# A two-layer decoder on one core: head of the cross-attention between the last output tiles, last denominators spread by a 0/1 product

## What was changed

In the first block, `sel` is a matrix of 0 and 1 that takes the denominator row of each head to that head's 16 rows. For the last group TensorE multiplies `OT` by it into PSUM rows 64 to 127, VectorE takes the reciprocal of the two halves from there (64 x 512 each) straight into `rden`, and scales `OTC` in two halves. Twelve of the second stage's opening tasks (`EARLY`: two transposes, four key groups, four query groups, two value groups) move into the first block: four ahead of the tiles, eight between them, their PSUM copied out by ScalarE. The tiles' normalisation goes from VectorE to GpSimd. The loads of `x1_dram` for batch 0 and of its context, the spreading of the context and the clearing of `v0r` move into the first block too; the second stage's buffers for them lie where the first stage's are already dead. The last eight stores are waited for only before the load that needs them. The value-rest groups (`vr`) of batch 0 move to steps 1 and 2 of the second block.

```diff
+    EARLY = [("x", 0, 0), ("x", 0, 1)] + [("k", 0, i) for i in range(4)]
+    EARLY += [("q", 0, 0), ("q", 0, 1), ("v", 0, 0), ("q", 1, 0), ("q", 1, 1), ("v", 0, 1)]
 # side_task
+        if h == 0 and l in (1, 2):
+            return "vr", 0, l - 1
 # first block, SyncE
-            denominators(G * B - 1)
-            inverses(G * B - 1)
+            sp.wait_ge(a_free, a_slots(UNITS))
+            sp.dma_start(ctxT_e[:, :, 0:K], t["ctxT"][0]...).then_inc(ctx_loaded, 16)
+            sp.wait_ge(pv_done, 8 * (G * B - 1))
+            for h in range(2):
+                sp.dma_start(X2_e[:, h, :, :], x1_dram[0, h * 512:(h + 1) * 512, :]...).then_inc(x2_loaded[h], 16)
+            sp.wait_ge(o_free, 2 * G * B)
+            for h in range(4):
+                sp.dma_start(OTC[64 + HD * h:64 + HD * (h + 1), (KC * B - 1) % OCN, :],
+                             OT[32 * h:32 * h + HD, 1, :]).then_inc(ot_moved, 16)
             for j in range(NT):
-                store_tile(B - 1, j)
-            sp.wait_ge(x_stored, 16 * NT * B)
+                sp.wait_ge(x_ready, 8 * (B - 1) + j + 1)
+                sp.dma_start(x1_dram[B - 1, j * P:(j + 1) * P, :], X0[:, j, :]).then_inc(last_stored, 16)
 # first block, TensorE
+            for n in range(NC):
+                pe.wait_ge(o_free, 2 * G * B - 1 + n)
+                nc.tensor.matmul(psB[64:128, n, :], sel[:, :], OT[:, 1, n * 512:(n + 1) * 512], start=True, stop=True,
+                                 tile_position=(0, 64), skip_group_check=True).then_inc(den_spread, 1)
+            for key in EARLY[0:4]:
+                early(key)
             pe.wait_ge(a_free, na.n)
...
-            pe.wait_ge(ot_scaled, KC * B)
             for j in range(NT):
                 na.up()
+                if j == 0 or j == NT // NC:
+                    pe.wait_ge(ot_scaled, KC * B + j // 4)
...
                 nc.tensor.matmul(late_tile(psA, j), OTC[:, (KC * B - 1) % OCN, j * P:(j + 1) * P], wo_a0[:, 1, :],
                                  start=False, stop=True, skip_group_check=True).then_inc(a_full, 1)
+                if 4 + j < len(EARLY):
+                    early(EARLY[4 + j])
 # first block, GpSimd
             for j in range(NT):
                 inverse_deviation(B - 1, j)
+                nc.gpsimd.tensor_scalar(X0[:, j, :], X0[:, j, :], mv[:, j, 0:1], rstd[:, j:j + 1],
+                                        ALU.subtract, ALU.mult).then_inc(x_ready, 1)
 # first block, VectorE
-            reciprocals(G * B - 1)
+            for n in range(NC):
+                dve.wait_ge(den_spread, n + 1)
+                link(nc.vector.reciprocal(rden[64:128, n * 512:(n + 1) * 512], psB[64:128, n, :]))
             dve.wait_ge(ot_moved, 64 * G * B)
-            dve.wait_ge(inv_loaded, 64 * G * B)
-            nc.vector.tensor_tensor(OTC[...], OTC[...], rden[:, :], ALU.mult).then_inc(ot_scaled, 1)
+            for n in range(NC):
+                at = slice(n * 512, (n + 1) * 512)
+                nc.vector.tensor_tensor(OTC[..., at], OTC[..., at], rden[:, at], ALU.mult).then_inc(ot_scaled, 1)
             for j in range(NT):
                 dve.wait_ge(a_full, na.up())
                 residual(late_tile(psA, j), j)
-                if j >= 2:
-                    normalise(B - 1, j - 2)
 # second block: the opening calls go on TensorE, ScalarE and VectorE; SyncE waits once
-            for s in range(2):
-                transpose_x(0, s)
-            for i in range(4):
-                project_keys(0, i)
-            for i in range(2):
-                queries(0, i)
-            project_values(0, 0)
-            project_value_rest(0, 0)
+                if h == 6:
+                    sp.wait_ge(last_stored, 16 * NT)
```

More of the change, by code:

```diff
@@ L120, in decoder_kernel, with second_buffers @@
     wv_x0 = sb("wv_x0", [P, KC, H * XD], F32, x0_weights)
+    def second_buffers(name, ctx):
+        ctxT, ctxR = sb("ctxT" + name, [P, KC, KP], F32, ctx), sb("ctxR" + name, [P, KC, 4, 32], F32, ctx)
+        wo_x0, v0r = sb("wo_x0" + name, [P, NP, D], F32, ctx), sb("v0r" + name, [P, 2, G, P], F32, ctx)
+        ptr, nmx = sb("ptr" + name, [P, 2, 512], F32, ctx), sb("nmx" + name, [P, 2, 4], F32, ctx)
+        psx, prx = sb("psx" + name, [P, 3, 4], F32, ctx), sb("prx" + name, [P, 3, 4], F32, ctx)
+        hconv, hconvb = sb("hconv" + name, [P, FH, 3], F32, ctx), sb("hconvb" + name, [P, FH], F32, ctx)
+        one, X2 = sb("one" + name, [P, 1], F32, ctx), sb("X2" + name, [P, 4, NT // 2, D], F32, ctx)
+        XT2, v0 = sb("XT2" + name, [P, KC, S], F32, ctx), sb("v0" + name, [P, 2, H * XD], F32, ctx)
+        kb, qx = sb("kb" + name, [P, 2, NP, K], F32, ctx), sb("qx" + name, [P, 2, 2, 512], F32, ctx)
+        return wo_x0, ctxT, ctxR, v0r, ptr, nmx, psx, prx, hconv, hconvb, one, X2, XT2, kb, v0, qx
+    early_stage = ExitStack()
+    (_, ctxT_e, ctxR_e, v0r_e, _, _, _, _, _, _, _, X2_e, XT2_e, kb_e, v0_e, qx_e) = second_buffers("_early", early_stage)
+    early_stage.close()
     first_stage = ExitStack()
@@ L143, in decoder_kernel @@
     asum = sb("asum", [P, 2], F32, first_stage)
+    sel = sb("sel", [P, 64], F32, first_stage)
     rs1 = sb("rs1", [P, 2], F32, first_stage)
@@ L147, in decoder_kernel @@
     W_AT = 12
+    x2_loaded = [top.enter_context(nc.semaphore(f"x_x_loaded{i}")) for i in range(2)]
+    ctx_loaded, late_scaled = top.enter_context(nc.semaphore("x_ctx_loaded")), top.enter_context(nc.semaphore("f_late_scaled"))
+    ctx_spread, v0r_cleared = top.enter_context(nc.semaphore("x_ctx_spread")), top.enter_context(nc.semaphore("x_v0r_cleared"))
+    last_stored = top.enter_context(nc.semaphore("f_last_stored"))
+    c_full, c_act = top.enter_context(nc.semaphore("x_c_full")), top.enter_context(nc.semaphore("x_c_freed_by_act"))
     def sem0(name):
@@ L168, in decoder_kernel @@
     inv_stored, inv_loaded, ot_scaled = sem0("f_inv_stored"), sem0("f_inv_loaded"), sem0("f_ot_scaled")
+    sel_made, den_spread = sem0("f_sel_made"), sem0("f_den_spread")
     var_ready, rstd_ready, x_ready, x_stored = sem0("f_var_ready"), sem0("f_rstd_ready"), sem0("f_x_ready"), sem0("f_x_stored")
@@ L225, in late_tile, with queries_task, out_task, values_task @@
         return ps[:, j % 4 // 2, at:at + D]
+    NU = B * NC * G
+    NM = 4 * NU
+    HALVES = B * NC
+    def queries_task(m):
+        return ("q", m // 4 + 1, m % 4) if m % 4 < 2 and 2 <= m // 4 + 1 < NU else None
+    def out_task(m):
+        o = m // 4 - G - 1
+        return ("o", o) if m % 4 == 2 and 0 <= o else None
+    def values_task(m):
+        return m // 4 - 1 if m % 4 == 3 and m >= 4 else None
+    def side_task(m):
+        h, l = m // 16, m % 16
+        b, n = h // NC, h % NC
+        if l in (4, 5) and h + 1 < HALVES:
+            return "x", h + 1, l - 4
+        if h == 0 and l in (1, 2):
+            return "vr", 0, l - 1
+        if n == 0 and l in (0, 1) and b:
+            return "vr" if l else "v", b, 1
+        if n == 1 and b + 1 < B and l in (0, 1, 8, 9):
+            return "k", b + 1, (0, 1, 8, 9).index(l)
+        if n == 1 and b + 1 < B and l in (12, 13):
+            return "vr" if l == 13 else "v", b + 1, 0
+        return None
@@ new lines, in decoder_kernel, with first_step, chunk_from, spread_from @@
+    STRIDE = 8 // SPILL
+    def first_step(f):
+        return 32 * f + 61
+    def chunk_from(m, n):
+        for f in range(SPILL):
+            c, r = divmod(m - n - first_step(f), STRIDE)
+            if r == 0 and 0 <= c < FH:
+                return FH * f + c
+        return None
+    def spread_from(m, n):
+        for f in range(SPILL + 1):
+            if m - n == first_step(f):
+                return f
+        return None
+    def row_tasks(m, part):
+        out = []
+        if part == 0 and chunk_from(m, 1) is not None:
+            out.append(("h", chunk_from(m, 1), 1))
+        if part == 1 and spread_from(m, -2) is not None:
+            out += [("tq", spread_from(m, -2), 0), ("tq", spread_from(m, -2), 1)]
+        if part == 1 and spread_from(m, -1) is not None:
+            out.append(("fi", spread_from(m, -1), 0))
+        if part == 1 and spread_from(m, 0) is not None:
+            out.append(("fi", spread_from(m, 0), 1))
+        if part == 1 and chunk_from(m, 0) is not None:
+            out.append(("h", chunk_from(m, 0), 0))
+        if part == 1 and spread_from(m, 40) is not None and spread_from(m, 40) < SPILL - 1:
+            out += [("ym", spread_from(m, 40), 0), ("ym", spread_from(m, 40), 1)]
+        return out
@@ new lines, in decoder_kernel, with number_slot @@
+    EARLY = [("x", 0, 0), ("x", 0, 1)] + [("k", 0, i) for i in range(4)]
+    EARLY += [("q", 0, 0), ("q", 0, 1), ("v", 0, 0), ("q", 1, 0), ("q", 1, 1), ("v", 0, 1)]
+    C_SLOT, C_FREED, C_OWNER = {}, {}, []
+    def number_slot(key):
+        C_SLOT[key] = len(C_OWNER) + 1
+        C_OWNER.append("dve" if key[0] in ("o", "vr", "h", "ym") else "act")
+        C_FREED[key] = C_OWNER.count(C_OWNER[-1])
+    for key in EARLY:
+        number_slot(key)
```

(166 more changed lines are left out.)

## The program it belongs to

```python
# layer 0, self-attention (causal), residual, layer norm
q, k, v = split(x @ w_in.T + b_in);  attn = softmax(q * 16**-0.5 @ k.T + causal)
x = layernorm(x + ((attn @ v) @ w_out.T + b_out))
# layer 0, cross-attention, residual, layer norm
q = x @ Wq.T + bq;  k = ctx @ Wk.T + bk;  v = ctx @ Wv.T + bv
x = layernorm(x + (softmax(q @ k.T / 8) @ v) @ Wo.T + bo)
# then a quantised feed-forward layer, and a second decoder layer
```

## Where the time went without the edit

| | |
|---|---|
| time, median of 3 runs | 2307.2 us (2304.66 to 2307.98) |
| profiled execution: its time, its span | 2305.3 us, 2303.5 us |
| PE, DVE, ACT, POOL busy | 87%, 62%, 52%, 32% of the span |
| granted TensorE clock, mean of the span | 0.952 |
| granted clock in 710-723, 723-741, 741-757 us | 1.00, 0.89, 0.61 |
| granted clock in 757-767, 767-779, 790-800 us | 0.50, 0.97, 0.66 |
| PE busy in 723-741 (18 us), 741-757 (16 us), 757-767 (10 us) | 7.79, 7.03, 3.57 us |

### One profiled run, no edit

One profiled execution on the slowest core, in us unless ns is written; L12 is line 12 of the kernel. 1 busy time (PEld: TensorE's weight loads), 2 busy tenths in 40 slices (PEclk: granted clock), 3 DMA queues, 4 the chain that ended last, 5 costly groups with the idle time before them and its releaser, 6 DMA issues. The chain is left out here.

```text
span 2303.5 us, 32739 instructions
## 1 busy us (share of the span) xinstructions
PE 1997.3 (87%) x11274; PEld 1117.9 (49%) x11274; DVE 1437.4 (62%) x2698; ACT 1205.6 (52%) x2758; POOL 726.2 (32%) x1040
## 2 busy tenths in 40 slices
PE   6899999999896699999999886979899967798886
PEld 3344444444342455565555554656566643344444
DVE  5665675676772465656888975576744344567645
ACT  2355655655554375566877760758532324364352
POOL 4261221220000200212553551585652322343323
PEclk8899999999999799999999998989999978899898
DMA  7536444444511200001011105100011256554421
GB/s 157 119 64 150 93 85 90 90 84 76 77 49 29 77 1 8 29 26 38 35 53 44 44 35 189 42 8 28 9 33 50 63 119 119 122 105 94 81 63 39
DMA packets 134470, 156.56 MB, mean 68 GB/s; under 512 B 38445, under 2 KB 104881, under 8 KB 134210
## 3 DMA queue, kind: packets, MB, share of 16 engines
q1 hardware_dynamic: 134306, 154.48, 29.4%
HBM read 99.16 MB, written 46.86 MB: 63 GB/s over the span
## 5 line engine op out<-in xcount | busy, mean ns | idle before, releaser
L733 DVE TENSOR_REDUCE negm_sb<-psA 128x1 f32<-128x640 f32 (+6 forms) x352 | 351.1, 1026 | 182.0 <-PE psA L407 175.6
L545 ACT ACTIVATE pbuf_sb<-psB 128x512 f32<-128x512 f32 (+1 forms) x608 | 329.7, 573 | 227.1 <-PE psB L419 198.6
L1273 ACT ACTIVATE pw_sb<-psA,nmx_sb 128x154 f32<-128x154 f32 x512 | 192.3, 390 | 133.5 <-DVE nmx_sb L1418 133.5
L416 PE MATMUL psB<-qst_sb,kst_sb 99*128 99x512 bf16 (+3 forms) x768 | 234.4, 334 | 19.8 <-issue 7.8
L405 PE MATMUL psA<-kst_sb,qst_sb 96*128 96x512 bf16 (+3 forms) x768 | 195.2, 330 | 7.6 <-DVE negm_sb L733 5.7
L1418 DVE TENSOR_REDUCE nmx_sb<-psA 128x4 f32<-128x616 f32 x128 | 101.9, 796 | 124.9 <-PE psA L1042 124.5
L433 PE MATMUL psO<-pbuf_sb,V_sb 128*32 128x512 f32 (+3 forms) x1536 | 162.6, 503 | 4.4 <-ACT OT_sb L531 2.2
L416 PEld LDWEIGHTS psB<-qst_sb,kst_sb 99*128 99x128 bf16 x768 | 74.9, 98 | 181.0 <-ACT pbuf_sb L545 128.1
L2950 DVE TENSOR_REDUCE negm_sb<-psA 128x2 f32<-128x320 f32 x256 | 115.7, 480 | 66.6 <-PE psA L2713 65.2
L2833 ACT ACTIVATE pb_sb<-psB 128x512 f32<-128x512 f32 x160 | 93.4, 601 | 119.4 <-PE psB L2723 114.3
L2713 PE MATMUL psA<-kst_sb,qst_sb 97*128 97x160 bf16 x512 | 82.9, 250 | 45.5 <-DVE negm_sb L2950 39.6
(11 more groups left out here) (306 smaller groups left out, 4213.9 us busy)
## 6 DMA issues: line engine op xcount, KB each, us to landing
qst_sb<-parts_dram SPq DMA_DIRECT2D x192, 128.0 KB, 4.7
parts_dram<-parts_sb SPq DMA_DIRECT2D x32, 384.0 KB, 2.6
kst_sb<-parts_dram SPq DMA_DIRECT2D x96, 128.0 KB, 7.7
OTC_sb<-OT_sb SPq DMA_DIRECT2D x128, 64.0 KB, 6.1
rden_sb<-dens_dram SPq DMA_DIRECT2D x128, 64.0 KB, 2.2
x_dram<-X_sb SPq DMA_DIRECT2D x64, 128.0 KB, 1.7
y_dram<-yw_sb SPq DMA_DIRECT2D x16, 512.0 KB, 2.8
Y_sb<-y_dram SPq DMA_DIRECT2D x16, 512.0 KB, 9.0
```

The source lines that it names most:

```text
L416: last = nc.tensor.matmul(psB[:, k, at:at + hi - lo], kst[0:MAX_ROWS, gg % 3, h, i * P:(i + 1) * P], qst[0:MAX_ROWS, gg % 3, h, lo:hi], st ...
L545: nc.scalar.activation(pbuf[:, key % 2, heads[0]:heads[-1] + 1, lo:hi], psB[:, (nb.n - 1) % 2, 0:len(heads) * (hi - lo)] .rearrange("p (h ...
L733: nc.vector.tensor_reduce(out=negm[:, gg % 2, heads[0]:heads[-1] + 1, j], in_=psA[:, (na.n - 1) % 2, :].rearrange("p (h n) -> p h n", h=le ...
L1273: last = nc.scalar.activation(pw[:, m % 2, h, :], psA[:, m % 2, at:at + K], ACT.Exp, bias=nmx[:, m % 2, h:h + 1], accum_out=psx[:, m % 3, ...
```

## Timing with the edit

Faster: a run takes 0.73% less time than it did.

| | before | after |
|---|---|---|
| time, median (range) | 2305.93 us (2302.74 to 2307.98, 4 runs) | 2288.61 us (2284.95 to 2293.3, 4 runs) |
| ratio | | 0.9927, 95% interval 0.9905 to 0.995 |
| profiled execution: time, span | 2305.3, 2303.5 us | 2293.3, 2291.5 us |
| mean granted TensorE clock | 0.952 | 0.954 |

The change is faster by 17.3 us in the medians. The profiled execution is the slowest of the four after the change, so its span differs by 12.0 only; where the difference arises is read from the order in time.

A forecast was written before the change was run, and what follows sets the result against it. The prediction took a chain, not a full engine, to bound the kernel where the change acts. First scores 20.4 us earlier plus 2 us from lighter first steps, the rest only shifting, gave 2285 us, range 2276 to 2294.

The forecast's parts named there:

- Denominators: End of the first block: two reciprocals replace the DRAM round trip, TensorE reaches the scaled values at about 738.7, 2.4 us won.
- Tiles: First block's eight output tiles: with opening products between them TensorE, no longer VectorE, sets the pace, 14.3 us to the last.
- First scores 20.4 us earlier: Start of the second block: block ends at 757, first scores at 757.4 instead of 777.79, 20.4 us won.
- First steps of the cross-attention lighter by 2 us: First two steps, 4.36 us each while also holding a query and a value group, should give back 2 us more.
- What follows shifts as it stands: Everything after the first two cross-attention steps only moves earlier, with no further gain or loss.
- Rival: the clock stays at half and the gain is eaten: Later cross-attention steps still wait for GpSimd and loads at half clock; about 2312 us; no separate chance given.
- the GpSimd term: End of the first block's last tile: GpSimd's deviation and normalisation were put at 1.6 us.

## Looking back

### Why the prediction was right in its sum and wrong in a step

The main cause of the gain is the head of the cross-attention: its opening products (transposes, keys, queries, values) no longer stand between the end of the first block and the first scores, but lie ahead of and between the first block's output tiles. Before the change, TensorE worked 25 of the 49 us between the last value product of the first stage and the first scores of the next; after it, 25 of 31 us, with more products in them and the granted clock at 1.00 instead of 0.61 in the tiles. In the traces 14.4 us of products and 4.1 us of waiting for the load of the rows went out of the way to the first scores, and the tiles grew by 4.7. With the head, its early loads and GpSimd's normalisation alone, and the last denominators by DRAM as before, the kernel took 2295.5 us beside 2310.3 before on the same chip, 14.8 less; with the denominators by the 0/1 product alone it took 2302.5, 7.8 less, of which its trace places 3.4. The whole change took 2288.6 beside 2305.9, in other runs: 17.3 us less, where 2285 had been forecast from 2307 (22 less).

- *Denominators: two reciprocals of 3.4 us each instead of a round trip through DRAM, 2.4 us won.* They took 6.76 us together, and the first scaled half was ready 8.6 us after the start of the last `OT` copy, as forecast. The gain was 3.6 us, because TensorE, which had been forecast to get there only after 10.0 us, came after 8.8: behind the products by `sel` its own first tasks took 7.0 us and not 8.2. The two transposes among them took 1.09 us at a granted clock of 1.00; in the kernel before they had taken 1.97 at 0.50. The Trainium skill, in "VectorE: DVE Perf Modes", section "First, the fixed hardware budget", says that the reciprocal runs an iterative divide, with a repeat count of 8; the trace agrees in kind, with 3.36 us for a reciprocal over 512 columns beside 0.69 for a multiplication over 512.
- *Tiles: TensorE paces them, 14.3 us from the first product to the last.* That stretch took 13.7 us (739.79 to 753.49), but the pace of the block's end was not TensorE's. **This is the step that failed.** GpSimd's last deviation and normalisation had been put at 1.6 us, some 0.7 of it for the normalisation; the normalisation took 1.24 us a tile and all of GpSimd's work 2.31 us, more than TensorE's 2.15, so GpSimd fell behind tile by tile and ended 4.9 us after VectorE. With the normalisation put back on VectorE, where it takes 0.4 us, the first scores came 27.2 us after the start of the last `OT` copy instead of 30.6, and the kernel took 2283.9 us beside 2310.3: ratio 0.9884 (0.9867 to 0.9902), where the whole change has 0.9927 (0.9905 to 0.995). The Trainium skill, in "GPSIMD Engine Reference", section 4.1 "Engine selection", sends elementwise work to VectorE, but calls GpSimd's one-input operations roughly line-rate. The first agrees with the trace; for this operation, a subtraction and a multiplication with two per-row operands, the measured 1.24 us against 0.4 decides against the second.
- *First scores 20.4 us earlier.* They came 18.5 earlier relative to the start of the last `OT` copy: 1.2 us better in the denominators, 3.1 worse in GpSimd's tiles.
- *First steps of the cross-attention lighter by 2 us.* They gave 3.1: the stretch from the first to the last scores fell from 588.2 to 585.1 us, and to 582.9 with the normalisation on VectorE, where TensorE idled 2.5 us and not 5.8 ahead of it; its first sixteen score records took 1.37 us there and 2.42 in the whole change.
- *What follows shifts as it stands.* So it did through the cross-attention: its first normalisation moved from 871.3 to 852.0 and its last from 1401.4 to 1382.1, 19.3 us both. The fourth block did not keep it: from its first scores to the end it took 456.0 us in the profiled execution instead of 448.7. Five other traces, with the head or without, show 445.7 to 452.3 there; that execution was the slowest of four, and what lengthened it is not shown.
- *Rival: the clock stays at half and the gain is eaten.* It did not come true. The granted clock, 0.61 and 0.50 in the tiles and the gap before, was 1.00 in the tiles after, where TensorE was busy for all of 16.0 us. The Trainium skill, in "TensorE: Matmul & The Clock Gate", Part 1, describes half rate as the default that activity lifts; the trace agrees: after 5.8 us without work the granted clock was 0.58 in the mean of the first 5.3 us of scores.

Local terms of 21.6 us (18.5 and 3.1) stand against 22.4 forecast: the GpSimd term was offset by better denominators and steps, so that the sum came out so close is in part luck. Of the 4.3 us between 21.6 and the 17.3 of the medians nothing was traced to the change. Fetching the context and the rows in the last group as well, while the second stage still fetched them and waited for them as before, cost nothing that could be measured (ratio 0.9998, 0.9981 to 1.0014).

### What to carry to other kernels

At the seam of two stages, look for work of the next stage that needs nothing of the last results, and put it where the engine idles for them; here TensorE's busy time stayed near 25 us though more products lay in it, as they stood inside waits that were there anyway and the granted clock was 1.00. When work moves to an engine that looks idle, multiply its whole cost per tile by the tiles: a chain of three small operations of 2.31 us on GpSimd set the end, though each tile had seemed to have room. Price an operation by a row of the same form, with the same arithmetic and the same operands, not by one of the same name and size.

### What the runs showed of the hardware

GpSimd's `tensor_scalar` over 128 x 256 float32 took 1.24 us (1.233 to 1.240 in eight) for a subtraction and a multiplication with two per-row operands, while a multiplication and an addition with a per-row operand and a constant had taken 0.48 in the kernel before (median of 24). The last of the eight ran with VectorE idle and took the same, so contention with VectorE is not the reason. Whether the kind of operand is, is not shown, and another pair of rows of the kernel before speaks for the arithmetic: over 128 x 2048 a subtraction and a minimum with two constants took 7.1 us, a multiplication and an addition with a per-row operand and a constant 1.98. VectorE's reciprocal took 3.36 us for 512 columns, 0.35 for 32 and 0.17 for 4, some 6.3 ns for each further column. In one trace transfers of 241 GB/s over 5 us beside running matmuls left the granted clock at 1.00.
